# Tiles of a graph layer ranked by their number of edges, with the idle sums of the gather window dealt by rank

## The edit

The keys of the sort carry a tile's rank by its number of edges (fewest first) in place of its number. For that the counts of the edges must be there before the sort: ScalarE makes 33 of the 49 that are needed, VectorE 16; the function `take_ranks` derives sizes and ranks, turns every edge's tile into its rank by 50 compares whose results TensorE adds up through an identity, and makes a permutation matrix that brings sizes and tile numbers into the order of the ranks. The sort's levels 1 to 7, on VectorE, come after that instead of before the statistics of the nodes. The idle sums are dealt so that rank k ends by quad 5(k+1). Some semaphores are merged into counters (`stats_made`, `fold_made`, `tail_fed`), with the same waits.

```diff
-IDLE_LOG = 12
-IDLE_STEP = 82
-assert 0 <= 50 * IDLE_STEP * NQ - NQ * 2 ** IDLE_LOG < 2 ** IDLE_LOG
+QUADS_A_TILE = 5
+SUMMED = 34
+EQ_RING = 4
...
-            for t in range(1, NT + 1):
+            for t in range(1, SUMMED):
...
+            pe.wait_ge(s("counts_ready"), 2)
+            pe.matmul(ps[:, 7, 0:NT + 1], ones[0:PT, :], counts[0:PT, :], start=True, stop=True).then_inc(s("stats_made"), 1)
+            pe.wait_ge(s("ranks_ready"), 1)
+            for k in range(2):
+                mm = pe.transpose(ps[0:NT, 6, k * P:(k + 1) * P], sizes[:, 2 * k, :], ident[:, :])
+            mm.then_inc(s("stats_made"), 1)
+            for t in range(NT):
+                pe.wait_ge(s("eq_made"), t + 1)
+                for k in range(2):
+                    mm = pe.matmul(ps[0:PT, k, 0:EQ // 2], ident_b[:, :], eq_ring[t % EQ_RING][:, k * EQ // 2:(k + 1) * EQ // 2], start=(t == 0), stop=(t == NT - 1))
+                mm.then_inc(s("eq_used"), 1)
+            pe.wait_ge(s("perm_made"), 1)
+            pe.matmul(ps[:, 7, 0:NT], rank_cols[:, 0:1].to_broadcast([NT, P]), perm[:, :], start=True, stop=True)
+            pe.matmul(ps[0:1, 7, P:P + NT], rank_cols[:, 2:3], perm[:, :], start=True, stop=True)
+            pe.matmul(ps[0:NT, 7, 2 * P:2 * P + 1], perm_step[:, :], rank_cols[:, 2:3], start=True, stop=True).then_inc(s("stats_made"), 1)
+
+            pe.wait_ge(s("keys_made"), 1)
...
-                if level == 15:
-
-                    pe.wait_ge(s("counts_ready"), 1)
-                    pe.matmul(ps[:, 7, 0:NT + 1], ones[0:PT, :], counts[0:PT, :], start=True, stop=True).then_inc(s("totals_made"), 1)
...
-                    for k in range(2):
-                        pe.matmul(ps[0:1, 4 + k, 0:half], ones[0:NT, 0:1], tcmp[:, k * half:(k + 1) * half], start=True, stop=True)
+                    each_quad = tcmp.rearrange("p (q c) -> p q c", c=QS)[:, :, 0]
+                    for k, step in enumerate((tile_step[:, :], ones[0:NT, 0:1])):
+                        pe.matmul(ps[0:1, 4 + k, 0:NQ], step, each_quad, start=True, stop=True)
...
-            link(dve.tensor_scalar(bin_i, bin_f, 1024.0, None, ALU.add))
-            link(dve.tensor_scalar(bin_i, bin_i, 20, None, ALU.logical_shift_left))
-            link(dve.tensor_tensor(keys.bitcast(I32)[0:PT, 0, 0:EQ], bin_i, code, ALU.bitwise_or))
+            link(dve.tensor_copy(bin_b, bin_f))
+            link(dve.tensor_copy(ident_b[:, :], ident[0:PT, 0:PT]))
+            for t in range(SUMMED, NT):
+                link(dve.tensor_scalar(eq_ring[2 + t % 2], bin_b, float(t), 0.0, ALU.is_lt, ALU.add, accum_out=counts[0:PT, t:t + 1]))
+            do.mark(dve.memset(counts[0:PT, NT:NT + 1], float(EQ)))
+            do.wait()
+            dve.sem_inc(s("counts_ready"), 1)
+
+            def take_ranks():
+
+                size, order, rank = (sizes[:, k, :] for k in range(3))
+                to_tile = bins[:, 0, :]
+                dve.wait_ge(s("stats_made"), STATS["totals"])
+                held = bins[:, 1, :]
+                do.mark(dve.tensor_copy(held, ps[:, 7, 0:NT + 1]))
+                do.mark(dve.memset(to_tile[:, 0:1], 0.0))
+                do.wait()
+                do.mark(dve.tensor_tensor(to_tile[:, 1:SUMMED], held[:, 1:SUMMED], held[:, 0:SUMMED - 1], ALU.subtract))
+                do.mark(dve.tensor_copy(to_tile[:, SUMMED:NT + 1], held[:, SUMMED:NT + 1]))
+                do.wait()
+                link(dve.tensor_tensor(size, to_tile[:, 1:NT + 1], to_tile[:, 0:NT], ALU.subtract))
+                link(dve.scalar_tensor_tensor(out=order, in0=size, scalar=64.0, in1=bin_id[:, 0:NT], op0=ALU.mult, op1=ALU.add))
+                link(dve.tensor_tensor(less, order.unsqueeze(1).to_broadcast([P, NT, NT]), order.unsqueeze(2).to_broadcast([P, NT, NT]), ALU.is_lt))
+                link(dve.tensor_reduce(rank, less, AX.X, ALU.add))
+                dve.sem_inc(s("ranks_ready"), 1)
+                for t in range(NT):
+                    if t >= EQ_RING:
+                        dve.wait_ge(s("eq_used"), t - EQ_RING + 1)
+                    dve.tensor_scalar(eq_ring[t % EQ_RING], bin_b, float(t), rank[0:PT, t:t + 1], ALU.is_equal, ALU.mult).then_inc(s("eq_made"), 1)
+                    if t == EQ_RING:
+                        dve.wait_ge(s("stats_made"), STATS["turns"])
+                        do.mark(dve.tensor_copy(rank_cols[:, 0:2].unsqueeze(2), ps[0:NT, 6, 0:2 * P].rearrange("p (k c) -> p k c", c=P)[:, :, 0:1]))
+                        do.mark(dve.tensor_copy(rank_cols[:, 2:3], lane[0:NT, :]))
+                        do.wait()
+                        link(dve.tensor_scalar(perm[:, :], iota_row[0:NT, 0:NT], rank_cols[:, 1:2], None, ALU.is_equal))
+                        do.mark(dve.tensor_tensor(perm_step[:, 0:NT - 1], perm[:, 1:NT], perm[:, 0:NT - 1], ALU.subtract))
+                        do.mark(dve.memset(perm_step[:, NT - 1:NT], 0.0))
+                        do.wait()
+                        dve.sem_inc(s("perm_made"), 1)
+                dve.wait_ge(s("eq_used"), NT)
+                bin_halves = bin_i.rearrange("p (k c) -> p k c", k=2)
+                link(dve.tensor_scalar(bin_halves, ps[0:PT, 0:2, 0:EQ // 2], 1024.0, None, ALU.add))
+                link(dve.tensor_scalar(bin_i, bin_i, 20, None, ALU.logical_shift_left))
+                link(dve.tensor_tensor(keys.bitcast(I32)[0:PT, 0, 0:EQ], bin_i, code, ALU.bitwise_or))
+                dve.sem_inc(s("keys_made"), 1)
+                dve.wait_ge(s("stats_made"), STATS["ranked"])
+                do.mark(dve.tensor_copy(sizes[:, 0, :], ps[:, 7, 0:NT]))
+                do.mark(dve.tensor_copy(first_tile[:, :], ps[0:1, 7, P:P + NT]))
+                do.mark(dve.tensor_copy(tile_step[:, :], ps[0:NT, 7, 2 * P:2 * P + 1]))
+                do.wait()
 
             def exchange(lo, up, out_lo, out_up):
                 do.mark(dve.tensor_tensor(out_lo, lo, up, ALU.min))
                 do.mark(dve.tensor_tensor(out_up, lo, up, ALU.max))
                 do.wait()
-
-            width = (NCK - 1) * P
-            cur = 1
-            link(dve.tensor_scalar(keys[:, cur, 0:width], keys[:, 0, 0:width], sign[:, 0:1], None, ALU.mult))
-            for level in range(1, 8):
-
-                gap = 1 << (level - 1)
-                lo, up = run_halves(keys[:, cur, :], width, gap)
-                cur = 1 - cur
-                exchange(lo, up[:, :, ::-1], *run_halves(keys[:, cur, :], width, gap))
-                while gap > 1:
-                    gap //= 2
-                    lo, up = run_halves(keys[:, cur, :], width, gap)
-                    cur = 1 - cur
-                    exchange(lo, up, *run_halves(keys[:, cur, :], width, gap))
...
+            take_ranks()
...
+            width = (NCK - 1) * P
+            cur = 1
+            link(dve.tensor_scalar(keys[:, cur, 0:width], keys[:, 0, 0:width], sign[:, 0:1], None, ALU.mult))
+            for level in range(1, 8):
+
+                gap = 1 << (level - 1)
+                lo, up = run_halves(keys[:, cur, :], width, gap)
+                cur = 1 - cur
+                exchange(lo, up[:, :, ::-1], *run_halves(keys[:, cur, :], width, gap))
+                while gap > 1:
+                    gap //= 2
+                    lo, up = run_halves(keys[:, cur, :], width, gap)
+                    cur = 1 - cur
+                    exchange(lo, up, *run_halves(keys[:, cur, :], width, gap))
...
-                    dve.wait_ge(s("totals_made"), 1)
                     T = slice(1, NT + 1)
                     quads_to, moved, last_by, first7, quads, held, idle = (bins[:, k, :] for k in range(7))
                     ceil_i, floor_i = bins_i[:, 0, :], bins_i[:, 1, :]
-                    link(dve.tensor_copy(held, ps[:, 7, 0:NT + 1]))
-                    link(dve.tensor_tensor(quads_to[:, T], held[:, T], held[:, 0:NT], ALU.subtract))
+                    link(dve.tensor_tensor_scan(quads_to[:, T], sizes[:, 0, :], ones[:, 0:NT], 0.0, ALU.add, ALU.mult))
                     link(dve.memset(quads_to[:, 0:1], 0.0))
                     do.mark(dve.tensor_scalar(ceil_i, quads_to, float(P - 1), None, ALU.add))
                     do.mark(dve.tensor_copy(floor_i, quads_to))
@@ -1510,14 +1588,15 @@
                     do.wait()
                     link(dve.tensor_scalar(ceil_i[:, T], ceil_i[:, T], QS_LOG, None, ALU.arith_shift_right))
                     link(dve.tensor_copy(quads[:, T], ceil_i[:, T]))
-                    link(dve.tensor_tensor_scan(quads_to[:, T], quads[:, T], ones[:, 0:NT], 0.0, ALU.add, ALU.mult))
-                    link(dve.tensor_scalar(idle[:, 0:1], quads_to[:, NT:NT + 1], -1.0, float(NQ), ALU.mult, ALU.add))
-                    link(dve.tensor_scalar(ceil_i, bin_id[:, :], idle[:, 0:1], float(IDLE_STEP), ALU.mult, ALU.mult))
-                    link(dve.tensor_scalar(ceil_i, ceil_i, IDLE_LOG, None, ALU.arith_shift_right))
-                    do.mark(dve.tensor_tensor(quads_to, quads_to, ceil_i, ALU.add))
```

(99 more changed lines are left out.)

1 line of the change is left out of this document (removed).

## The computation

```python
def _gnn_layer(x, row, col, W, b, g, beta):
    neigh = x[col]
    agg = jax.ops.segment_sum(neigh, row, num_segments=n)
    deg = jax.ops.segment_sum(jnp.ones((row.shape[0],), x.dtype), row, num_segments=n)
    deg = jnp.maximum(deg, 1.0)[:, None]
    h = (x + agg / deg) @ W.T + b
    ...
    return jax.nn.silu(hn)

edge_index = jnp.stack([src, dst])
xn = _layernorm(x, axis=-1)
x = x + _L0_gnn_ref(xn, edge_index, ...) + _L0_mix_ref(xn[None], ...)[0]   # two _gnn_layer, and a mixing layer
x = x + _L0_ffn_ref(_layernorm(x, axis=-1)[None], ...)[0]
```

## Where the time went without the edit

| what | value |
|---|---|
| median of 3 runs | 3240.48 us (3229.97 to 3242.56) |
| profiled execution, its own time | 3218.17 us |
| span of its profile | 3216.3 us |
| PE (TensorE) busy | 2313.5 us, 72% |
| ACT (ScalarE) busy | 1623.2 us, 50% |
| POOL (GpSimd) busy | 1642.1 us, 51% |
| DVE (VectorE) busy | 1407.1 us, 44% |
| granted TensorE clock, mean | 0.828 |

### One profiled run, no edit

The page is one execution under the profiler, slowest core; times in us unless marked ns, Lnnn a source line. Parts: engine busy times, 40 slices in busy tenths (PEclk is TensorE's granted clock), DMA queues, the critical chain, the costliest instruction groups (busy, mean ns, idle before and its releaser), DMA issues.

```text
span 3216.3 us, 34117 instructions
## 1 busy us (share of the span) xinstructions
PE 2313.5 (72%) x8923; PEld 1635.3 (51%) x8923; DVE 1407.1 (44%) x3188; ACT 1623.2 (50%) x3910; POOL 1642.1 (51%) x1745
## 2 busy tenths in 40 slices
PE   0767567777776777759467777767777656899999
PEld 0543344545555555545245555555455544455567
DVE  8899113333333333417513333334333312899721
ACT  7300445655655566445445564555565543565422
POOL 0002666666666666650366666666666664244300
PEclk9886778878888888778677878888888778799999
DMA  6200333333333333343333333333333335510001
GB/s 166 80 0 27 97 98 94 99 98 96 96 100 97 96 98 95 96 107 91 105 93 92 100 97 96 98 96 99 99 97 96 92 95 134 129 45 17 1 17 64
DMA packets 101271, 280.80 MB, mean 87 GB/s; under 512 B 29211, under 2 KB 43369, under 8 KB 97088
## 3 DMA queue, kind: packets, MB, share of 16 engines
q0 software_dynamic: 75904, 210.74, 23.0%
q1 hardware_dynamic: 12184, 55.08, 6.5%
q10 hardware_dynamic: 13000, 12.80, 1.3%
HBM read 252.91 MB, written 25.60 MB: 87 GB/s over the span
## 4 chain that ended last, share of the span: by engine, by line
PE 33%; another core or an unknown queue 22%; DVE 16%; ACT 15%; issue 12%; DMA 0%; DVEq 0%; ACTq 0%; SPq 0%; POOL 0%
PE ps L1042 13%; ACT arena_b L697 7%; ACT big L699 3%; PE ps L1061 3%; PE ps L1262 3%; DVE arena_a L1296 3%; PE ps L1161 3%; DVE arena_a L1297 2%; PE ps L1128 2%; PE ps L1150 2%; PE ps L1078 1%; DVE big L1629 1%; DVE nodes L1683 1%; PE ps L1144 1%
## 5 line engine op out<-in xcount | busy, mean ns | idle before, releaser
L566 POOL DMA_INDIRECT big<-table,arena_a x1568 | 1506.4, 961 | 985.0 <-issue 443.0
L1042 PE MATMUL ps<-big 128*125 x3968 | 1096.1, 426 | 552.1 <-issue 395.3
L1042 PEld LDWEIGHTS ps<-big 128*125 128x125 f32 x3968 | 819.8, 210 | 797.3 <-issue 663.1
L1629 DVE TENSOR_TENSOR big<-ps,big 125x257 f32 x496 | 211.1, 426 | 1542.6 <-remote 1036.8
L697 ACT ACTIVATE arena_b<-iota_row,arena_a 128x125 f32<-128x125 f32 x1984 | 601.8, 386 | 63.5 <-remote 19.1
L699 ACT ACTIVATE big<-arena_b,ones 128x1000 f32<-128x1000 f32 x248 | 280.1, 1130 | 52.9 <-remote 37.6
L1061 PE MATMUL ps<-arena_b,nodes 128*125 128x384 f32 x400 | 203.7, 633 | 32.2 <-issue 32.2
L1683 DVE RECIPROCAL nodes<-nodes 125x512 f32<-125x512 f32 x50 | 167.7, 3353 | 1.7
L1061 PEld LDWEIGHTS ps<-arena_b,nodes 128*125 128x125 f32 x400 | 85.5, 236 | 107.9 <-issue 92.3
L594 POOL TENSOR_TENSOR arena_b<-arena_b,head 125x512 f32<-125x512 f32 x50 | 55.0, 1101 | 159.1 <-DVE head L1741 159.1
L727 ACT ACTIVATE nodes<-ps 128x500 f32<-128x500 f32 x50 | 29.4, 587 | 208.6 <-remote 201.6
(11 more groups left out here) (387 smaller groups left out, 3101.1 us busy)
## 6 DMA issues: line engine op xcount, KB each, us to landing
big<-table,arena_a POOLq DMA_INDIRECT x1568
table<-nodes SPq DMA_DIRECT2D x9, 1120.0 KB
nodes<-table SPq DMA_DIRECT2D x4, 1680.0 KB
nodes<-table ACTq DMA_DIRECT2D x50, 125.0 KB
mix_rows<-nodes ACTq DMA_DIRECT2D x50, 125.0 KB
nodes<-in_x_dram SPq DMA_DIRECT2D x5, 1120.0 KB
big<-mix_rows SPq DMA_DIRECT2D x5, 1120.0 KB
nodes<-in_x_dram SPq DMA_DIRECT2D x10, 560.0 KB
```

The lines of the kernel that those rows point to most:

```text
L566: pool.indirect_dma_start(gat[:, GRP * slot + k, 0:D], None, table[l], bass.IndirectOffsetOnAxis(ap=s_dst[:, n:n + 1], axis=0)).then_inc(s ...
L1042: mm = pe.matmul(ps[0:PT, SUM_BANKS[q % SB], 0:257], onehot[:, ROUND * (r % 2) + QS * k + n, :], gat[:, bass.ds(slots[QS * k + n], 1), :]. ...
L1629: dve.tensor_tensor(at, ps[0:PT, SUM_BANKS[q % SB], 0:257].unsqueeze(1), at, ALU.add).then_inc(s("agg_added"), 1)
```

## Forecast, written ahead of the run

The prediction took gathers at a fixed pace to bound the windows and VectorE's chain the preamble. 55 us added, less 3 hidden and 5 gained, made 47 us slower: 3,288 us, between 3,258 and 3,312.

## Timing with the edit

The kernel now needs 0.88% more time.

| what | before | after |
|---|---|---|
| median of 10 runs each, us | 3234.64 (3225.2 to 3242.56) | 3263.41 (3256.53 to 3269.58) |
| ratio, 95% interval | 1 | 1.0088 (1.0072 to 1.0104) |
| profiled execution, its own time, us | 3218.17 | 3260.41 |

The change made the kernel slower by 0.88%, 28.5 us of 3234.64. The profiled execution of before was faster than all ten runs, so the two traces lie 42 us apart; the runs, not that pair, tell the size.

A forecast was written before the change was run, and what follows sets the result against it.

The forecast's parts named there:

- 55 us of new operations on VectorE: Preamble, ahead of the sort: counts 14 us, compares 30, wide operations 6, small links, casts and waiting 5.
- 3 us of waits hidden: Preamble: about 3 us of waiting on weights gets hidden behind the added work.
- 5 us gained in the gather windows: Gather windows of both layers: 5 us allowed for a few ring waits and the tails.
- This step of the prediction: Preamble: VectorE is the chain; 28 sort exchanges took 17.3 us with no idle time before them.
- The fifty compares: Preamble, VectorE: fifty compares over 125x800, estimated at 30 us, the ring of four to TensorE included.
- The sixteen counts: Preamble, VectorE: sixteen counts over 125x800 ahead of the sort, estimated at 14 us.
- The two wide operations: Preamble, VectorE: two 2,500-wide operations ahead of the sort, estimated at 6 us.
- casts, small links: Preamble, VectorE: small links, two casts and waiting for ScalarE's 33 counts, estimated at 5 us.
- the step that was argued: Gather windows: gathers bound at a fixed pace, about 11.5 us a group, 1,127 us a layer; even tiles land no row earlier.
- a coincidence: Gather window: GpSimd's restart 0.3 us after the chain's long wait was read as one landing freeing consumer and ring together.
- The strongest other side: Gather windows: uneven tiles keep the ring full; half of GpSimd's 155 us a layer vanishes, about 3,130 us; faster 0.16.

## Afterwards

### Why the prediction was right on the time and wrong on the reason

The forecast was 47 us slower: 55 us of new operations on VectorE, less 3 us of waits hidden and 5 us gained in the gather windows. Measured were 28.5 us (1.0088) and, in a second measurement, 38.3 us (1.0118). From the terms as they came out, 45 us, nothing hidden and 8 us gained, 37 us would follow. The measured 3263.41 us lies in the stated range, 5 us above its lower end; that it held is the width of the range as much as the sum.

**Main cause: 45 us more on VectorE's chain ahead of the sort, which the new order does not earn back.** With the new preamble run but the old order and the old dealing kept, the kernel took 1.0142 (1.012 to 1.0164) of the time before, 46 us more. In the trace, level 8 of the sort begins at 128.38 us in place of 83.33, and the first gather 44 us later. This step of the prediction, that VectorE has no gaps there and so every operation put on it ahead of the sort moves all that follows, held.

**The terms.** The fifty compares were put at 30 us and took 18.8 (59.6 to 78.4 us): 424 ns each, but one starts every 0.34 us, and they waited only 0.5 us for TensorE's ring of four. This is the term that was mis-sized: it was priced from passes over f32 and int32 data (0.58 us), and the compares run on bf16. The sixteen counts were put at 14 us and took 16.5 (17.99 to 34.48): a pass over the same bf16 data took 986 ns with an accumulator and another 83 ns for its readout. The two wide operations took 5.6 us (forecast 6); casts, small links, the keys (less the key operations that were there before) and the wait for TensorE's last sum make up the other 4 us (forecast 5), and ScalarE's counts cost no wait. The Trainium skill, "VectorE: DVE Perf Modes", section "The perf-mode tier table", gives a scalar operation on bf16 in SBUF four times the plain rate and a reduction the plain one. The trace agrees on which is faster: 2,500 elements reduced took 2,758 ns, 0.91 elements a ns, and the compares did 800 in 0.34 us, 2.4 a ns from start to start. The factor measured is 2.6 and not four, and it is the one that counts here.

**The 3 us of waiting on weights that were to be hidden** were not there to hide. VectorE's waits between the preamble's first and second sort stage are 1.20 and 2.12 us in both traces.

**The windows: nearly nothing, for another reason.** 5 us of gain were allowed for the windows. The new dealing put into the old kernel alone, without ranks, gave 8 us (ratio 0.9976, 0.996 to 0.9992). But the step that was argued, that the landing of the gathered rows sets the pace and so one landing frees TensorE and the ring together, failed; the rows that it quoted do not name a landing, nor the tile being summed. With half of every row moved, 107.98 MB in place of 210.74, the pauses stayed (2.2 to 3.7 us) and the windows were 1,145 and 1,149 us from first to last gather, where that reasoning wanted about 990. Telling TensorE of a landed group one group earlier did nothing either: its waits for the telling fell from 59.2 to 2.1 us in layer 0, and the windows stayed at 1,149 and 1,147 us.

What fills the window instead is GpSimd's own issue. In layer 0 after, its 784 gathers kept it busy for 756.5 us, with 221.8 us between them in which it waited for nothing that the profile shows, and 159.5 us of pauses. What ends the pauses can be read from SyncE's own waits, in the trace after, 900 to 1,100 us (line waited for: us in total, times, longest):

```profile
SPq L491 <- PE ps L1074: 98.1, 10, 20.7
SPq L491 <- remote: 86.9, 5, 20.8
```

L491 is the line that frees a group of the ring, and the only count that it waits for is that of TensorE's finished sums. Over the whole of layer 0 SyncE waited 80 times for that count, and only twice for a landing, once of them for the layer's first group. With TensorE's 2.1 us of waiting for landed groups when it was told early, this leaves neither the bytes nor the number of the rows as what the ring waits for. The prediction leaned on a coincidence: before, GpSimd restarted at 1041.43 us, 0.3 us after a long wait ended in the chain of work that ended last. VectorE, which waits for the same count of sums as SyncE, began its next addition at that instant, so what came there was finished sums, letting go of VectorE and of the ring at one time. Timeline of VectorE before:

```profile
1041.41 0.42 DVE L1629 TENSOR_TENSOR big<-ps,big 125x257 f32 x1 [3.13 <-remote]
```

**The strongest other side**, that uneven tiles make the pauses, so that half of them vanish and the kernel falls to about 3,130 us, is refuted by their sums: 159.9 us in 58 pauses before and 159.5 us in 55 after, in layer 0, and 163.9 and 160.8 us in layer 1. The price that it put on all of them, 155 us a layer, was close.

**What the ranks bought.** Nothing that could be measured: with ranks, but the idle sums dealt evenly, the kernel took 1.0147 (1.0127 to 1.0166), the same as with the new preamble and no ranks. The dealing alone, which needs no ranks and so no preamble, gave 8 us.

**Still open.** Why dealing by tile gives 8 us was not isolated. Nor why the two measurements of the change differ by 10 us; their intervals (1.0072 to 1.0104 and 1.0092 to 1.0144) overlap. And what holds TensorE's sums back in a burst of gathers, told of below, was not tried.

### What to carry to other kernels

Work that is added ahead of a serial stage can cost its full length, as here 45 us on VectorE moved the first gather by 44; add it up from rows of the same engine, data type and form, and look separately at operations with an accumulator. Before paying for an ordering, run its cheap half alone: here the dealing gave 8 us, and the ranks, the expensive half, nothing that could be measured. Two engines that are released at the same instant do not show which of them waited for what: take away the suspected cause (here half of the bytes) before building on it.

### What the runs showed of the hardware

TensorE slows to a crawl in the later part of a burst of gathers, with nothing in the profile that it waits for. Over the 38 bursts of sixteen gathers in layer 0 after, it began on average 10.4 matmuls in a window of 2 us some 6 us into the burst, and 1.2 in one some 18 us into it; in the 36 such bursts of the kernel before, 10.6 and 1.3. Timeline of PE after, in the burst that GpSimd began at 1008.33 us:

```profile
1004.68 7.40 PE L1074 MATMUL ps<-big 128*125 x32
...
1014.59 3.51 PE L1074 MATMUL ps<-big 128*125 x15 [0.34 <-issue]
1018.33 0.38 PE L1074 MATMUL ps<-big 128*125 x1 [0.23 <-issue]
1020.45 0.38 PE L1074 MATMUL ps<-big 128*125 x1 [1.74 <-issue]
1022.54 0.38 PE L1074 MATMUL ps<-big 128*125 x1 [1.71 <-issue]
1024.65 0.59 PE L1074 MATMUL ps<-big 128*125 x1 [1.73 <-issue]
1026.76 0.59 PE L1074 MATMUL ps<-big 128*125 x1 [1.53 <-issue]
1028.16 0.59 PE L1074 MATMUL ps<-big 128*125 x1 [0.81 <-issue]
1029.56 4.99 PE L1074 MATMUL ps<-big 128*125 x11 [0.81 <-issue]
```

and VectorE's additions of the sums, from the same trace:

```profile
1012.94 0.43 DVE L1708 TENSOR_TENSOR big<-ps,big 125x257 f32 x1 [1.81 <-PE ps L1074]
1031.43 0.43 DVE L1708 TENSOR_TENSOR big<-ps,big 125x257 f32 x1 [11.41 <-remote]
1032.15 0.43 DVE L1708 TENSOR_TENSOR big<-ps,big 125x257 f32 x1 [0.29 <-DVE big L1708]
1032.88 0.43 DVE L1708 TENSOR_TENSOR big<-ps,big 125x257 f32 x1 [0.29 <-DVE big L1708]
```

Matmuls that follow each other at 0.23 us (32 in 7.40 us) come one in 1.4 to 2.1 us from 1018 to 1029.6 us, and no sum reaches VectorE from 1012.94 to 1031.43 us; then three come 0.72 us apart, and GpSimd restarts at 1031.55. The profile counts eight of these records to a sum (3,968 for 496), so the sixteen begun from 1014.59 to 1018.33 us are two whole sums; VectorE, idle from 1020.03 us, adds the first of them only at 1031.43.

Three suspects can be struck off. The matmuls do not lack gathered rows: in the trace before, those that crawl from 1020.9 to 1029.3 us belong to the mixing layer (L1099 and L1105) and read none. With half of each row moved the same stretch looks the same (one matmul in 1.4 to 2.8 us from 1025.3 to 1035.9 us, in a burst that began at 1013.10), so the bytes are not what slows TensorE. Nor does the clock begin it. Windows of 2 us after (us, then busy time of PE, PEld, DVE, ACT and POOL with their instructions, granted clock, DMA share, GB/s):

```profile
1018.00:1020.00 2.00, 0.48 (x2) 0.18 (x1) 1.97 (x3) 0.33 (x1) 1.39 (x3) 1.00 0.39 114
1026.00:1028.00 2.00, 0.59 (x1) 0.28 (x1) 0.00 (x0) 0.00 (x0) 1.56 (x2) 0.50 0.34 88
1030.00:1032.00 2.00, 1.75 (x4) 0.78 (x3) 0.43 (x1) 0.90 (x3) 0.45 (x1) 0.50 0.00 0
```

The crawl starts at a granted clock of 1.00 (2.4 GHz); the clock falls to 0.50 (1.2 GHz) only after TensorE has been mostly idle from 1018 us on. In the last of these windows no DMA moves anything, while the ring still waits for the sums until 1031.55 us. Whether the gathers' issue is what slows TensorE, the runs do not show. It fits that the pace of the windows moved so little with anything that was tried on the order, the telling or the bytes.
